# A second cross attention: output products in halves, the next batch's first key ropes in heads four and six

## The chip, the cores and the metric

The kernel runs on one core of one Trainium2 chip. The metric is the time of one execution on the device in microseconds (us); lower is better. A core has TensorE (PE, matrix products; its weight loads are listed as PEld), VectorE (DVE), ScalarE (ACT), GpSimd (POOL) and SyncE (SP, which issues transfers). Each engine works through a queue of its own in program order, and the queues are tied together by semaphores alone. SBUF is the memory that the engines read, PSUM the one that TensorE writes, in eight banks.

## The reference, cut to what matters

The program is a decoder of six sublayers on 4 batches of 256 tokens of width 256. The fifth, the second cross attention, is the one that is touched:

```python
q = (draft_hidden @ Wq.T).reshape(bsz, draft_len, H, HD)          # 16 heads of 128
q = _rms_norm(q, q_norm_w).transpose(0, 2, 1, 3)
kv_in = jnp.concatenate([context_hidden, draft_hidden], axis=1)   # 256 context + 256 own tokens
k = (kv_in @ Wk.T).reshape(bsz, total_len, KVH, HD)               # 4 key heads
v = (kv_in @ Wv.T).reshape(bsz, total_len, KVH, HD).transpose(0, 2, 1, 3)
k = _rms_norm(k, k_norm_w).transpose(0, 2, 1, 3)
q = _rope(q, draft_position_ids)
k = _rope(k, full_position_ids)
scores = jnp.einsum('bhqd,bhkd->bhqk', q, k) * SCALE
probs = jax.nn.softmax(scores, axis=-1)
attn = jnp.einsum('bhqk,bhkd->bhqd', probs, v)
return attn @ Wo.T
```

Its result is added to x, and a layernorm follows (`x = _layernorm(x + ...)`), then a mixture of experts. All is float32.

## The kernel before, in words

The kernel is one program with a function per engine and sublayer; `cross2` is there once for each of PE, ACT, DVE and POOL. Each loops over the four batches b = 0 to 3. The order of work is written out by hand, and every wait is a semaphore count.

A batch has an **opening** and then 16 **heads**. Its 12 tiles of 128 rows and 512 columns are numbered n: keys 0 and 1 from the context, keys 2 and 3 from the batch's own tokens, and queries 4 to 11 (four groups of four heads, two token tiles each). Each tile goes through a chain: PE `project(n)` (L922), ACT copies it out of PSUM (L1444) and sums squares (`square`, L1463, four parts), DVE makes the rope's two products (`rope`, L1933 and L1939), POOL adds them (L2323; L2334 scales a key tile by its root), PE turns the tile (`turn(n)`, L937), and ACT copies it out (L1474). Roots of the sums of squares are Newton steps of tiny instructions, on DVE for key tiles 2 and 3, on POOL for the others (L2181 to L2196). Key tiles 0 and 1 of all batches but the first were projected earlier and lie in SBUF (`KC`).

The opening handles tiles up to 7 (`EARLY` is 8), the values (L946) and, for b > 0, the output products of the batch before (`output(m)`, L956, 16 heads each for two token tiles), whose results DVE adds to x (`add`, L1911). Tiles 8 to 11 are projected in heads 0, 2, 4, 6 and turned in heads 1, 3, 5, 7.

A head h on PE is `turn_p(h)` (L1043, the probabilities turned, two parts of m), `scores(h + 2)` (L1030) and `weigh(h)` (L1054, the probabilities times the values). On DVE it is, for both m, `bias(h + 1, m)` (row maximum L1960, bias L1962) and `inverse(h, m)` (L1969, L1971: the probabilities divided by their sum), then a copy of head h - 1's result (L1983). ACT makes the exponentials (`probs`, L1521) and copies the turned probabilities (L1536).

On top of that DVE has `rope(b, 8..11)` in heads 1, 3, 5, 7, the two `apply_norm` of the batch before (L1620) after head 3, and `rope(b + 1, 0)`, `rope(b + 1, 1)` after heads 12 and 13; ACT squares those two in heads 9 and 10. POOL builds the next batch's cosine and sine tables (L2224, L2227) after tile 11, and the layernorm roots `rstd_tile` (one column, L2181 to L2189) after tile 7.

## Time and profile before

| | |
|---|---|
| median of 3 runs | 1194.17 us (1192.51 to 1195.98) |
| the profiled execution, its own time | 1193.77 us |
| its span (first to last instruction) | 1191.8 us |
| PE busy in the span | 86% |
| DVE, ACT, POOL busy | 62%, 53%, 44% |
| chain that ended last, by engine | PE 44%, DVE 23%, ACT 7% |

Busy shares are averages over six sublayers. The second cross attention lies between about 530 and 1062 us of the span. In a timeline each row is a run of like instructions on one engine: its start, how long it lasts, engine, line, operation, operands, count, and in brackets how long the engine had been idle and what released it. The ends of matrix products are modelled, so the distance between two starts is the safer measure.

### The profile page before, as it was taken

To read this page: it belongs to the slowest core of one execution; us is meant where nothing else is said; L and a number is where in the kernel's file an instruction comes from. 1 tells how busy PE (TensorE), PEld (TensorE's weight loads), DVE (VectorE), ACT (ScalarE), POOL (GpSimd) and SP (SyncE) were. 2 spreads that over 40 slices of the span, in tenths; PEclk is the share of its full clock that TensorE was granted. 3 is DMA by queue.
4 is the path that set the end of the run, shared out by engine and by line. 5 is a ranking of instruction groups with operands and counts; after the bars stand their busy time and mean duration, and the time that the engine had idled before them with its cause. 6 is when DMAs were issued, how large, how long until landed. Compare 5 with 4: busy or idle time off the path is not lost.

```text
span 1191.8 us, 14636 instructions
## 1 busy us (share of the span) xinstructions
PE 1019.7 (86%) x4522; PEld 668.5 (56%) x4522; DVE 744.1 (62%) x1708; ACT 626.7 (53%) x1595; POOL 525.1 (44%) x726
## 2 busy tenths in 40 slices
PE   7789877876878899898899989988998899998880
PEld 2446555765444347553466746665666556664770
DVE  3689789894787113797477547655766566535334
ACT  6778779980545311435667356735675456510341
POOL 3988788890153831123424262325332433015342
PEclk9859888998887999998999989999999999998895
DMA  3133322231980000100000000000000000003983
GB/s 112 38 133 90 99 86 63 91 116 40 358 246 1 1 1 1 33 1 1 1 1 1 1 1 0 2 1 1 1 1 1 0 1 1 1 1 137 301 252 106
DMA packets 36764, 69.10 MB, mean 58 GB/s; under 512 B 3848, under 2 KB 21260, under 8 KB 35920
## 3 DMA queue, kind: packets, MB, share of 16 engines
q1 hardware_dynamic: 33856, 63.43, 16.8%
q0 software_dynamic: 2256, 4.21, 1.0%
q8 instruction: 37, 0.61, 0.2%
q10 hardware_dynamic: 576, 0.52, 0.1%
q14 instruction: 39, 0.32, 0.1%
HBM read 58.69 MB, written 17.72 MB: 64 GB/s over the span
## 4 chain that ended last, share of the span: by engine, by line
PE 44%; DVE 23%; ACT 7%; issue 7%; POOL 5%; DMA 2%; SPq 0%; ACTq 0%; POOLq 0%; DVEq 0%
PE psum L1030 6%; PE psum L1054 5%; PE psum L956 5%; PE psum L782 5%; PE psum L922 4%; DVE arena L1960 4%; DVE arena L1971 3%; PE psum L1043 3%; POOL arena L2279 3%; PE psum L1125 2%; ACT arena L1346 2%; PE psum L790 2%; DVE arena L1798 2%; DVE arena L1939 2%; DVE arena L1933 2%
## 5 line engine op out<-in xcount | busy, mean ns | idle before, releaser
L2279 POOL TENSOR_TENSOR arena<-arena 128x1024 f32<-128x1024 f32 x64 | 155.1, 2445 | 31.4 <-PE psum L615 18.5
L2323 POOL TENSOR_TENSOR arena<-arena 128x512 f32<-128x512 f32 x48 | 52.8, 1100 | 250.9 <-DVE arena L1939 250.6
L1960 DVE TENSOR_REDUCE arena<-psum 128x1 f32<-128x512 f32 x128 | 87.9, 687 | 63.5 <-PE psum L1030 63.4
L1054 PE MATMUL psum<-arena 128*128 128x256 f32 x512 | 122.2, 380 | 5.6 <-ACT arena L1536 5.6
L1030 PE MATMUL psum<-arena 128*128 128x512 f32 x256 | 125.3, 616 | 0.0
L1054 PEld LDWEIGHTS psum<-arena 128*128 128x128 f32 x512 | 96.3, 189 | 45.0 <-issue 26.9
L1536 ACT ACTIVATE arena<-psum 128x512 f32<-128x512 f32 x128 | 74.2, 598 | 60.5 <-PE psum L1043 58.7
L1521 ACT ACTIVATE arena<-psum,arena 128x512 f32<-128x512 f32 x128 | 98.6, 782 | 7.9 <-DVE arena L1962 7.8
L1759 DVE TENSOR_TENSOR_SCAN arena<-arena,psum 128x1024 f32<-128x1024 f32 x39 | 88.1, 2275 | 22.5 <-PE psum L635 18.7
L1933 DVE TENSOR_TENSOR arena<-arena 128x512 f32<-128x512 f32 x48 | 34.1, 709 | 92.6 <-issue 38.4
L1043 PE MATMUL psum<-arena 128*128 128x128 f32 x512 | 75.7, 278 | 16.4 <-DVE arena L1971 12.5
L1043 PEld LDWEIGHTS psum<-arena 128*128 128x128 f32 x512 | 58.1, 141 | 41.6 <-DVE arena L1971 23.7
L615 PE MATMUL psum<-arena 128*128 128x128 f32 x512 | 75.8, 302 | 5.1 <-POOL arena L2279 5.0
L1444 ACT ACTIVATE arena<-psum 128x512 f32<-128x512 f32 x42 | 25.1, 597 | 104.0 <-PE psum L922 104.0
L922 PE MATMUL psum<-arena 128*128 128x512 f32 x168 | 78.8, 592 | 0.0
L615 PEld LDWEIGHTS psum<-arena 128*128 128x128 f32 x512 | 66.9, 158 | 19.0 <-POOL arena L2279 10.8
L1971 DVE TENSOR_SCALAR arena<-arena 128x512 f32<-128x512 f32 x128 | 66.2, 517 | 4.6
L1285 ACT ACTIVATE arena<-arena 128x256 f32<-128x256 f32 x156 | 66.1, 497 | 0.6 <-PE psum L635 0.6
L1030 PEld LDWEIGHTS psum<-arena 128*128 128x128 f32 x256 | 46.2, 200 | 36.1 <-issue 36.1
L1346 ACT ACTIVATE arena<-psum,arena 128x256 f32<-128x256 f32 x64 | 29.9, 478 | 63.6 <-DVE arena L1784 63.6
L1759 DVE TENSOR_TENSOR_SCAN arena<-psum,arena 128x1024 f32<-128x1024 f32 x25 | 57.3, 2290 | 5.7 <-POOL arena L2279 2.2
L1463 ACT ACTIVATE arena<-arena 128x128 f32<-128x128 f32 x192 | 57.2, 310 | 0.8
(291 smaller groups left out, 2179.8 us busy)
## 6 DMA issues: line engine op xcount, KB each, us to landing
arena<-bc_rows SPq DMA_DIRECT2D x64, 256.0 KB, 3.2
arena<-experts_of SPq DMA_DIRECT2D x31, 384.0 KB, 4.2
experts_of<-in_moe SPq DMA_DIRECT2D x3, 2048.0 KB, 23.6
arena<-in_attn SPq DMA_DIRECT2D x1, 5408.0 KB, 25.0
rows_of<-arena SPq DMA_DIRECT2D x1, 3983.5 KB, 43.0
arena<-in_ffn SPq DMA_DIRECT2D x1, 3136.0 KB, 10.2
arena<-in_in SPq DMA_DIRECT2D x4, 512.0 KB, 5.8
arena<-in_ctx SPq DMA_DIRECT2D x1, 2048.0 KB, 9.6
```

Source lines behind the costliest of these rows:

```text
L615: mm = pe.matmul(y_at(j, t), HC[:, it % 3, j * HALF + t * P:j * HALF + (t + 1) * P], ident, start=False, stop=(st == NS - 1), is_transpose ...
L922: mm = pe.matmul(bank(7 if n >= EARLY else 6 + (n + (b > 0)) % 2), src[:, k, i * P:(i + 1) * P], w[:, k, lo:lo + 512], start=(k == 0), sto ...
L1030: mm = pe.matmul(bank(2 * (h % 2) + m), QTR[:, h, m * P:(m + 1) * P], KTR[:, h // 4, :], start=True, stop=True)
L1043: mm = pe.transpose(psum[:, 4 + m, kt * P:(kt + 1) * P], PR5[:, h % 2, m, kt * P:(kt + 1) * P], ident)
L1054: mm = pe.matmul(psum[:, 6, 0:L], v[:, (h // 4) * HD:(h // 4 + 1) * HD], PT5[:, kt, :], start=(kt == 0), stop=(kt == KT - 1))
L1285: e = act.activation(TB[i % 2][:, t, :], DTUT[:, k % 2, t, :], ACT.Copy, scale=BT[:, 4 * (k // 2) + t, st:st + 1])
L1521: act.activation(PR5[:, h % 2, m, :], bank(2 * (h % 2) + m), ACT.Exp, scale=q_rs[:, c:c + 1], bias=nbias[:, g % 4:g % 4 + 1], accum_out=ps ...
L1536: act.activation(PT5[:, :, m * P:(m + 1) * P], bank(4 + m).rearrange("p (k n) -> p k n", k=KT), ACT.Copy).then_inc(S["pt5_copied"], 1)
L1759: dve.tensor_tensor_scan(H[:, it % 3, :], decay, term, 0.0, ALU.mult, ALU.add).then_inc(S["h_ready"], 1)
L1960: step(dve.tensor_reduce(nmax[:, g % 4:g % 4 + 1], bank(2 * (h % 2) + m), AX.X, ALU.max, negate=True))
L1971: dve.tensor_scalar(PR5[:, h % 2, m, :], PR5[:, h % 2, m, :], rinv[:, g % 4:g % 4 + 1], None, ALU.mult)\
L2279: pool.tensor_tensor(HC[:, it % 3, :].rearrange("p (m t) -> p m t", m=2), H[:, it % 3, :].rearrange("p (m t) -> p m t", m=2), CB[:, it % 4 ...
```

## The change

- Each `output(m)` is cut into two halves of eight heads. The opening of a batch b > 0 is written in another order: `turn(0)` and `turn(1)` come first, then projections, output halves and turns alternate.
- `project(2)` of the next batch moves from the opening into head 15 of the batch before, ahead of `turn_p(15)`.
- `turn(6)` and `turn(7)` move from in front of `scores(0)` to behind `scores(0)` and `scores(1)`, in all batches; ACT's copies of them move likewise.
- `rope(b + 1, 0)` and `rope(b + 1, 1)` move from heads 12 and 13 to heads 4 and 6 of DVE, into two buffers of their own (`RTK`); their squares on ACT move from heads 9 and 10 to heads 4 and 6. `rope_place(b, n)` gives a tile's place in the new order.
- `add` moves from tiles 2 and 3 to tiles 4 and 6, `apply_norm` from head 3 to head 12, `rstd_tile` from tile 7 to tile 11.
- The tables are built in two parts: keys 0 and 1 after tile 8, the rest after tile 11. POOL also scales both early key tiles after tile 11.

```diff
@@ -56,6 +56,15 @@
 FILLS = 2 * (B - 1) * CTXT_TILES
+def rope_place(b, n):
+    if b > 0 and n < CTXT_TILES:
+        return rope_place(b - 1, 9 + n) + 1
+    first = n if b == 0 else 14 + 12 * (b - 1) + n - 2
+    return first + (min(max(n - 9, 0), 2) if b + 1 < B else 0)
...
+        RTK = view((m6.at - 2 * 512, 2 * 512)).rearrange("p (i n) -> p i n", i=2)
...
+        def turned(b, n):
+            return RTK[:, n, :] if b > 0 and n < CTXT_TILES else RT1[:, n % 2, :]
...
-                    def project(n):
+                    def project(n, b=b):
...
-                        pe.wait_ge(S["rope_sum"], g + 1)
+                        pe.wait_ge(S["rope_sum"], rope_place(b, n) + 1)
...
                             mm = pe.transpose(psum[:, 7 if n >= EARLY else 4 + n % 2, h * P:(h + 1) * P],
-                                              RT1[:, n % 2, h * P:(h + 1) * P], ident)
+                                              turned(b, n)[:, h * P:(h + 1) * P], ident)
...
-                    def output(m):
-                        if m == 0:
+                    def output(m, half=None):
+                        if m == 0 and half != 1:
                             pe.wait_ge(S["at_copied"], QH * b)
                             pe.wait_ge(S["p5_ready"], 2 * QH * b)
-                        for h in range(QH):
+                        for h in range(QH) if half is None else range(half * QH // 2, (half + 1) * QH // 2):
                             mm = pe.matmul(psum[:, m + 2 * (b == B), 0:D], AT[:, h, m * P:(m + 1) * P], woT[:, h, :],
                                            start=(h == 0), stop=(h == QH - 1))
-                        mm.then_inc(S["out_ps"], 1)
+                        if half != 0:
+                            mm.then_inc(S["out_ps"], 1)
...
                         values(1)
                         turn(5)
                         project(7)
-                        turn(6)
-                        turn(7)
                     else:
-                        project(2)
-                        output(0)
                         turn(0)
+                        turn(1)
                         project(3)
-                        turn(1)
-                        output(1)
+                        output(0, 0)
+                        project(4)
+                        output(0, 1)
                         turn(2)
-                        project(4)
+                        project(5)
+                        output(1, 0)
                         turn(3)
-                        project(5)
+                        project(6)
+                        output(1, 1)
+                        turn(4)
                         values(2)
+                        project(7)
+                        turn(5)
                         values(3)
-                        turn(4)
-                        project(6)
-                        turn(5)
-                        project(7)
-                        turn(6)
-                        turn(7)
...
-                        if h == 0:
+                        if b > 0 and h == 0:
+                            pe.wait_ge(S["x_added"], 4 * NT + 2 * b)
+                        if b == 0 and h < 2:
+                            pe.wait_ge(S["v_copied"], KT)
+                        if b > 0 and h == 1:
                             pe.wait_ge(S["v_copied"], KT + CTXT_TILES * b)
-                            if b > 0:
-                                pe.wait_ge(S["x_added"], 4 * NT + 2 * b)
...
                     scores(0)
+                    turn(6)
                     scores(1)
+                    turn(7)
                     for h in range(QH):
+                        if h == QH - 1 and b + 1 < B:
+                            project(2, b + 1)
                         turn_p(h)
...
                             if n == 6:
                                 values(0, 2)
                                 values(1, 3)
-                            turn(n - 1)
+                            if n < 7:
+                                turn(n - 1)
                         values(2, 0)
                         values(3, 1)
                     else:
@@ -1503,13 +1522,12 @@
                         turn(0)
                         for n in range(3, EARLY):
                             project(n)
+                            if n == EARLY - 1:
+                                values(0, 2)
                             square(b, n)
-                            if n == 6:
-                                values(0, 2)
-                                values(1, 3)
                             turn(n - 2)
-                        turn(EARLY - 2)
-                    turn(EARLY - 1)
+                        values(1, 3)
+                    turn(EARLY - 2)
...
                     probs(0)
+                    turn(EARLY - 1)
...
-                        if h in (9, 10) and b + 1 < B:
-                            square(b + 1, h - 9)
+                        if h in (4, 6) and b + 1 < B:
+                            square(b + 1, h // 2 - 2)
...
-                        dve.wait_ge(S["table_ready"], b + 1)
+                        dve.wait_ge(S["table_ready"], 2 * b + 1 if b > 0 and n < CTXT_TILES else 2 * b + 2)
...
-                        if g >= 2:
-                            dve.wait_ge(S["tr_ps"], g - 1)
-                        dve.tensor_tensor(RT1[:, n % 2, :].rearrange("p (h d) -> p h d", h=4),
+                        if b > 0 and n < CTXT_TILES:
+                            dve.wait_ge(S["tr_ps"], 12 * (b - 1) + n + 1)
+                        elif g >= 2:
+                            dve.wait_ge(S["tr_ps"], g - 3 if n < 4 and b > 0 else g - 1)
+                        dve.tensor_tensor(out,
                                           raw5.rearrange("p (h d) -> p h d", h=4),
...
-                        if b > 0 and n in (2, 3):
-                            add(2 * (b - 1) + n - 2)
+                        if b > 0 and n in (4, 6):
+                            add(2 * (b - 1) + n // 2 - 2)
...
                         if h % 2 == 1 and EARLY + h // 2 < 12:
                             rope(b, EARLY + h // 2)
-                        if h == 3 and b > 0:
+                        if h == 12 and b > 0:
                             apply_norm(5, 2 * b - 2)
                             apply_norm(5, 2 * b - 1)
-                        if h in (12, 13) and b + 1 < B:
-                            rope(b + 1, h - 12)
+                        if h in (4, 6) and b + 1 < B:
+                            rope(b + 1, h // 2 - 2)
...
-            def tables(b):
+            def tables(b, part):
...
-                pool.wait_ge(S["sines_ready"], 3)
-                step(table(KCOS, KSIN, attn["k_w"], attn["k_w_swap"], 0, KT))
-                table(QCOS, QSIN, attn["q_w"], attn["q_w_swap"], CTXT_TILES, 2).then_inc(S["table_ready"], 1)
+                if part == 0:
+                    pool.wait_ge(S["sines_ready"], 3)
+                    last = table(KCOS[:, 0:2, :], KSIN[:, 0:2, :], attn["k_w"], attn["k_w_swap"], 0, CTXT_TILES)
+                else:
+                    step(table(KCOS[:, 2:, :], KSIN[:, 2:, :], attn["k_w"], attn["k_w_swap"], CTXT_TILES, KT - CTXT_TILES))
+                    last = table(QCOS, QSIN, attn["q_w"], attn["q_w_swap"], CTXT_TILES, 2)
+                last.then_inc(S["table_ready"], 1)
...
+                def rope_sum(b, n):
+                    at = rope_place(b, n)
+                    pool.wait_ge(S["t1_ready"], 3 * (at + 1))
+                    pool.tensor_tensor(turned(b, n), turned(b, n), RT2, ALU.add).then_inc(S["rope_sum"], 1)
+                def scale_key(b, n):
+                    pool.wait_ge(S["rope_sum"], rope_place(b, n) + 1)
+                    k3 = turned(b, n).rearrange("p (h d) -> p h d", h=KVH)
+                    pool.tensor_tensor(k3, k3, k_rs[:, KVH * n:KVH * (n + 1)].unsqueeze(2).broadcast_to([P, KVH, HD]),
+                                       ALU.mult).then_inc(S["k_scaled"], 1)
...
                 for b in range(B):
-                    for n in range(12):
-                        g = 12 * b + n
-                        pool.wait_ge(S["t1_ready"], 3 * (g + 1))
-                        pool.tensor_tensor(RT1[:, n % 2, :], RT1[:, n % 2, :], RT2, ALU.add).then_inc(S["rope_sum"], 1)
+                    for n in range(0 if b == 0 else CTXT_TILES, 12):
+                        rope_sum(b, n)
...
+                            pool.wait_ge(S["krs_ready"], n + 1 if b == 0 else CTXT_TILES * (b + 1) + n - 1)
+                            scale_key(b, n)
                         elif n % 2 == 1:
...
-                        if n == 11 and b + 1 < B:
-                            tables(b + 1)
-                        if n == EARLY - 1 and b > 0:
+                        if b + 1 < B:
+                            if n == 8:
+                                tables(b + 1, 0)
+                            if n in (9, 10):
+                                rope_sum(b + 1, n - 9)
+                            if n == 11:
+                                tables(b + 1, 1)
+                                pool.wait_ge(S["ss_ready"], 4 * (rope_place(b + 1, 1) + 1))
+                                keys = slice(0, CTXT_TILES * KVH)
+                                step(inverse_root(k_rs[:, keys], k_ss[:, keys], 1.0 / HD, RMS_EPS))
+                                scale_key(b + 1, 0)
+                                scale_key(b + 1, 1)
+                        if n == 11 and b > 0:
                             rstd_tile(5, 2 * b - 2)
                             rstd_tile(5, 2 * b - 1)
```

The opening of batch 1 on PE, before: the last `weigh` of batch 0 (L1054), then `project(2)` (L922), `output(0)` (L956), and so on to the turns 6 and 7 (L937, eight transposes in one row) and the first scores (L1030).

```order
L1054 MATMUL psum<-arena 128x256 x4
L922 MATMUL psum<-arena 128x512 x2
L956 MATMUL psum<-arena 128x256 x16
L937 MATMUL psum<-arena 128x128 x4
L922 MATMUL psum<-arena 128x512 x2
L937 MATMUL psum<-arena 128x128 x4
L956 MATMUL psum<-arena 128x256 x16
...
L937 MATMUL psum<-arena 128x128 x4
L922 MATMUL psum<-arena 128x512 x2
L937 MATMUL psum<-arena 128x128 x8
L1030 MATMUL psum<-arena 128x512 x4
```

The same place in the changed program, from its head 15: L935 is `project`, L950 `turn`, L969 `output`, L959 `values`, L1043 `scores`, L1056 `turn_p`, L1067 `weigh`.

```order
L935 MATMUL psum<-arena 128x512 x2
L1056 MATMUL psum<-arena 128x128 x8
L1067 MATMUL psum<-arena 128x256 x4
L950 MATMUL psum<-arena 128x128 x8
L935 MATMUL psum<-arena 128x512 x2
L969 MATMUL psum<-arena 128x256 x8
...
L950 MATMUL psum<-arena 128x128 x4
L959 MATMUL psum<-arena 128x512 x2
L1043 MATMUL psum<-arena 128x512 x2
L950 MATMUL psum<-arena 128x128 x4
L1043 MATMUL psum<-arena 128x512 x2
L950 MATMUL psum<-arena 128x128 x4
```

One projection now stands ahead of the last `turn_p`, and the last two turns stand behind scores. The amount of work is the same.

POOL after tile 11 of batch 1, before: the tables of batch 2 (a pair of 512 columns, a pair of 256), and then nothing until the next batch's first rope sum (L2323).

```order
L2342 TENSOR_SCALAR arena<-arena 128x8
L2224 TENSOR_TENSOR arena<-arena 128x512
L2227 TENSOR_TENSOR arena<-arena 128x512
L2224 TENSOR_TENSOR arena<-arena 128x256
L2227 TENSOR_TENSOR arena<-arena 128x256
L2323 TENSOR_TENSOR arena<-arena 128x512
```

In the changed program L2368 is the query root's last step, L2246 and L2249 the tables, L2203 a root's first step, L2354 the key scaling; the roots of one column at the end are `rstd_tile`.

```order
L2368 TENSOR_SCALAR arena<-arena 128x8
L2246 TENSOR_TENSOR arena<-arena 128x256
L2249 TENSOR_TENSOR arena<-arena 128x256
L2246 TENSOR_TENSOR arena<-arena 128x256
L2249 TENSOR_TENSOR arena<-arena 128x256
L2203 TENSOR_SCALAR arena<-arena 128x8
...
L2354 TENSOR_TENSOR arena<-arena 128x512 x2
L2203 TENSOR_SCALAR arena<-arena 128x1
...
L2211 TENSOR_SCALAR arena<-arena 128x1
L2349 TENSOR_TENSOR arena<-arena 128x512
```

A key root, two scalings and two layernorm roots now stand between the tables and the next batch.

## Rows read from the trace of the kernel before

**Rows 1.** Timeline of PE, end of batch 1 and opening of batch 2.
```profile
791.91 2.00 PE L1054 MATMUL psum<-arena 128*128 128x256 f32 x8 [0.71 <-ACT arena L1536]
793.75 1.88 PE L922 MATMUL psum<-arena 128*128 128x512 f32 x4
795.47 7.09 PE L956 MATMUL psum<-arena 128*128 128x256 f32 x32
802.40 0.60 PE L937 MATMUL psum<-arena 128*128 128x128 f32 x4
...
826.48 0.66 PE L937 MATMUL psum<-arena 128*128 128x128 f32 x4 [2.17 <-POOL arena L2323]
828.86 1.12 PE L937 MATMUL psum<-arena 128*128 128x128 f32 x4 [1.73 <-POOL arena L2323]
829.77 4.61 PE L1030 MATMUL psum<-arena 128*128 128x512 f32 x8
...
836.98 1.88 PE L1030 MATMUL psum<-arena 128*128 128x512 f32 x4
```

**Rows 2.** Timeline of PE, the same two ends of the opening of batch 1.
```profile
665.99 2.00 PE L1054 MATMUL psum<-arena 128*128 128x256 f32 x8 [0.71 <-ACT arena L1536]
...
712.65 1.88 PE L1030 MATMUL psum<-arena 128*128 128x512 f32 x4
```

**Rows 3.** Windows: stretch, length, busy time by engine, then PE's granted clock.
```profile
828.00:832.00 4.00, 3.14 (x7) 1.93 (x8) 0.21 (x1) 0.91 (x2) 3.09 (x12) 0.57 0.00 0
```

**Rows 4.** Timeline of ACT, opening of batch 2: copies of tiles 2, 7 and turned 5, 6.
```profile
795.66 0.60 ACT L1444 ACTIVATE arena<-psum 128x512 f32<-128x512 f32 x1 [3.81 <-PE psum L922]
...
825.44 0.60 ACT L1444 ACTIVATE arena<-psum 128x512 f32<-128x512 f32 x1
...
827.25 1.06 ACT L1474 ACTIVATE arena<-psum 128x512 f32<-128x512 f32 x2
```

**Rows 5.** Timeline of PE, first scores and scores(2) of batch 0.
```profile
581.55 3.60 PE L1030 MATMUL psum<-arena 128*128 128x512 f32 x8
...
587.75 1.88 PE L1030 MATMUL psum<-arena 128*128 128x512 f32 x4
```

**Rows 6.** Timeline of PE, turn_p of heads 4, 13 and 14 of batch 2.
```profile
859.80 0.66 PE L1043 MATMUL psum<-arena 128*128 128x128 f32 x4 [0.73 <-DVE arena L1971]
...
905.36 0.66 PE L1043 MATMUL psum<-arena 128*128 128x128 f32 x4 [0.22 <-DVE arena L1971]
...
911.28 0.66 PE L1043 MATMUL psum<-arena 128*128 128x128 f32 x4 [1.38 <-DVE arena L1971]
```

**Rows 7.** Timeline of DVE, batch 2: apply_norm after head 3, heads 5, 12, 13.
```profile
855.46 1.50 DVE L1620 TENSOR_SCALAR arena<-arena 128x256 f32<-128x256 f32 x2
...
861.36 0.69 DVE L1960 TENSOR_REDUCE arena<-psum 128x1 f32<-128x512 f32 x1 [1.28 <-PE psum L1030]
...
900.77 0.68 DVE L1933 TENSOR_TENSOR arena<-arena 128x512 f32<-128x512 f32 x1
...
902.14 0.69 DVE L1960 TENSOR_REDUCE arena<-psum 128x1 f32<-128x512 f32 x1
...
910.02 1.21 DVE L1971 TENSOR_SCALAR arena<-arena 128x512 f32<-128x512 f32 x1
```

**Rows 8.** Timeline of POOL: layernorm roots of batch 2's opening, root and tables after tile 11.
```profile
833.63 0.19 POOL L2181 TENSOR_SCALAR arena<-arena 128x1 f32<-128x1 f32 x1
...
837.46 0.19 POOL L2181 TENSOR_SCALAR arena<-arena 128x1 f32<-128x1 f32 x1
...
881.15 0.20 POOL L2181 TENSOR_SCALAR arena<-arena 128x8 f32<-128x8 f32 x1 [1.11 <-ACT arena L1463]
...
886.21 1.44 POOL L2224 TENSOR_TENSOR arena<-arena 128x512 f32<-128x512 f32 x1
...
889.09 0.74 POOL L2224 TENSOR_TENSOR arena<-arena 128x256 f32<-128x256 f32 x1
...
909.85 1.09 POOL L2323 TENSOR_TENSOR arena<-arena 128x512 f32<-128x512 f32 x1
```

25 lines of the change are left out of this document (9 added, 16 removed).

## The prediction

> **What bounds the kernel now.** I read the shares of busy time first, then the chain that ended last: PE leads both, and in the second cross attention it is nearly always at work. So a stretch there is worth what PE's queue loses in waits, and I read its timeline for starts that come later than the work ahead of them allows. The reader is to see two kinds. (1) In each opening with b > 0 PE waits 2.17 us for turn(6) and 1.73 for turn(7), both for POOL's rope sum [rows 1]; the first scores behind them then run at a granted clock of 0.57 over 828 to 832 us [rows 3]. This is half speed (1.2 of 2.4 GHz) for most of that stretch, after PE had done two turns in some 4 us. (2) In the heads PE waits for DVE's L1971: 0.73 in head 4, 0.22 in head 13, 1.38 in head 14 [rows 6]. The other batches look the same, but batch 0 has no apply_norm and batch 3 no ropes for a next batch.
>
> **The openings.** I measure from the start of the last weigh to the start of scores(2), both of which the change keeps. Before: 836.98 - 791.91 = 45.07 us for batch 2 [rows 1], 712.65 - 665.99 = 46.66 for batch 1 [rows 2]; for batch 3 I take their mean, 45.9. The sum is 137.6.
>
> Now the new order, in starts after the weigh. Costs, start to start [rows 1]: weigh 1.84, projection 1.72, a whole output 6.93 (a half 3.47), turn 0.43; a values tile is a projection by its shape. So turn(0) 1.84, turn(1) 2.27, project(3) 2.7, output(0,0) 4.4, project(4) 7.9, output(0,1) 9.6, turn(2) 13.1, project(5) 13.5, output(1,0) 15.2, turn(3) 18.7, project(6) 19.1, output(1,1) 20.9, turn(4) 24.3, values(2) 24.8, project(7) 26.5, turn(5) 28.2, values(3) 28.6, end 30.4. I find no wait in it: turns 0 and 1 were roped in heads 4 and 6, tile 2 has ten microseconds for its chain, tile 5 is projected by 15.2 and turned at 28.2.
>
> scores(0) waits for ACT's copy of turn(5). Project(7) ends at 28.2 and its copy 0.8 later (793.75 + 1.72 ends at 795.47, the copy at 796.26) [rows 1, 4]. Behind it stand a values copy, four squares and turn(5)'s copy: from a tile's copy to the next turn's copy 1.8 [rows 4], the values copy about 0.5, the turn's own 0.5 (two in 1.06) [rows 4]. 28.4 + 1.8 + 0.5 + 0.6 = 31.4 with its signal, so PE waits 1.0.
>
> From scores(0) to scores(2) batch 0 takes 587.75 - 581.55 = 6.2 us at full clock [rows 5], bound by maximum, exponential and division. Now turn(6) and turn(7) lie in between, 0.9 together, and I charge them in full: 31.4 + 7.1 = 38.5. Project(2), ahead of the last turn_p, adds 1.72 that the weigh's start now carries. After: 40.2. Gains 6.5, 4.9 and 5.7: **17.1**. Of this some 1 to 2.5 an opening is the half clock that I expect to go.
>
> **Start of batch 0.** Its scores(0) now waits for all values, copied by ACT after four squares, instead of turn(7). That costs little, but ACT's copy of turn(7) falls behind the first exponentials, and turn_p(0) waits for it: I take **+0.8**, bounds 0 and 2 (a whole copy, two exponentials and turn_p's wait).
>
> **The heads.** A rope takes DVE 902.14 - 900.77 = 1.37 us. The gap on DVE where it now goes is 1.28 in head 5, ahead of L1960 [rows 7]; one like it follows in head 6. In those heads PE also has a projection, and both ropes are charged 0. Without this cover they would cost 1.37 each. Taken away:
> - apply_norm after head 3 (1.50 on DVE [rows 7]): the wait of 0.73 [rows 6], three batches: -2.2; with the small wait ahead of it I take -2.8.
> - ropes and key scalings around heads 13 and 14: 0.22 + 1.38 [rows 6], three batches: -4.8. The 1.38 is not the rope alone. DVE's L1971 took 1.21 instead of 0.49 while POOL's L2323 ran from 909.85 to 910.94 [rows 7, 8].
>
> Added:
> - the first tables (two operations of 0.74 [rows 8]) now run beside DVE's head 2 and hold up one L1971 by about 0.5: three batches, +1.5.
> - two key scalings, back to back, now meet DVE's heads 10 and 11, where a head without a projection is no longer than DVE's own loop: by the 0.72 above and a smaller one, 0.9; three batches, +2.7.
> - apply_norm after head 12 in batch 3, in place of nothing: DVE 1.50, as the rope there cost 0.22: +0.4.
> - **the late roots**, batches 1 and 2. apply_norm at head 12 waits for POOL's rstd_tile, which now stands last. POOL ends the query root at 886.21; four table operations of 0.74 and their gaps 3.2; the key root as the query root, 886.21 - 881.15 = 5.1; two scalings 2.2; then two layernorm roots of 837.46 - 833.63 = 3.8 each [rows 8]. That gives 900.5 and 904.3. DVE is through head 12 at 900.77 [rows 7], some 0.9 later with the scalings; it applies the first tile and stands for the second until 904.3, and head 13 starts on DVE at 905.0. Where it started at 902.14 PE lost only 0.22, so PE now loses 905.0 - 902.3 = 2.7: twice, +5.4. Behind it stand all of DVE's maxima and divisions, for which PE waits.
>
> Bounds of the last term: 0.5 a batch if the roots run 20% faster, 4.5 if they run as the slowest instances among them. Heads together: -2.8 - 4.8 + 1.5 + 2.7 + 0.4 + 5.4 = **+2.4**.
>
> One rule bears on these sums. The Trainium skill, page "SBUF — State Buffer", section "Who interferes with whom", says that VectorE (with two inputs in SBUF, or in a two-port mode) and GpSimd take a shared port pair in turn, the first holding it for its whole instruction while the other is blocked fully. The L1971 above agrees: 1.21 us, ending 0.29 after POOL's operation. By the rule the moved ropes (two inputs in SBUF) and POOL's small steps add up rather than overlap, which the third rival takes further.
>
> **Sum.** 1193.8 - 17.1 + 0.8 + 2.4 = 1179.9 us, against the profiled execution's own time; the median of the runs lies 0.4 above it. I say **1180**, 1.2% faster.
>
> **The rivals.**
> 1. The clock still falls, in the openings or behind the wait at head 13. For it: openings keep about 3 us of waits in 38. Against it: they are apart, with busy stretches between. From scores(0) to scores(2) batch 2 took 7.2 at half clock and batch 0 6.2; batch 1's opening took 1.6 more than batch 2's. With 1 to 2.5 in five places: 1187.
> 2. The late roots are hidden and the openings flow better, as turn(5)'s copy comes in time: -5.4 and -3: 1172.
> 3. POOL falls far behind (the slower side). Between head 8 and the second root POOL runs 33 tiny steps (15 of the key root, 18 of the layernorm roots). The query root's 16 took 5.1, 0.32 each, beside DVE [rows 8]. If each step had to wait for a whole L1971 of 0.49, the last root would come 16 us later, PE would stand in head 13 in batches 1 and 2, and the time would be 1212. Against it: the 5.1 was measured beside the same DVE work. It decides from 8.8 us a batch more than my 2.7. The page's rule is what would do it.
> 4. The ropes in heads 4 and 6 don't fit, as POOL's query root stands ahead of their sums: 1.37 x 6 = 8.2: 1188.
> 5. The wait only moves: turn(5)'s copy or the chain behind scores(0) takes back all that turn(6) and turn(7) lost, and it ends at 1194.
>
> **How the numbers follow.** My forecast 0.62, for it alone 1176 to 1184; rival 1 0.12, rival 2 0.12, rival 3 0.04, rival 4 0.07, rival 5 0.03. The range 1172 to 1188 holds the forecast and rivals 1, 2 and 4 about their middles, and leaves out the others and the tails of these, under 2 in 10. Within 0.3% (3.6 us), which is about what a measurement of this kernel can tell from no change, lies only rival 5: 0.03. Slower is rival 3, 0.04; faster 0.93.
>
> **What the new profile would show.** No long wait ahead of turn(6) and turn(7), a wait near 1.0 ahead of scores(0) released by ACT's L1474 copy, granted clock 1.00 throughout the openings, and 40 us from the last weigh to scores(2). No wait in head 4. In batches 1 and 2 one wait of 2 to 4 us in head 13, with DVE idle before its second apply_norm and POOL as releaser; none in batch 3. The prediction is wrong if the clock row stays near 0.5 in an opening, if DVE waits for POOL in heads 4 to 6, or if head 12's wait is far from 2.7.

## The result, and the profile after

| | before | changed |
|---|---|---|
| median | 1192.8 us (1191.57 to 1195.98, 5 runs) | 1172.71 us (1171.16 to 1174.62, 5 runs) |
| ratio | | 0.9818, 95% interval 0.98 to 0.9836 |
| the profiled execution's own time | 1193.77 us | 1172.24 us |
| its span, mean granted clock | 1191.8 us, 0.928 | 1170.3 us, 0.936 |

The kernel became 20.1 us faster in the medians and 21.5 us in the two profiled executions. Forecast were 13.9 against the profiled one, so 1172.7 lies at the lower edge of the range of 1172 to 1188 and outside the 1176 to 1184 that the forecast kept for itself. PE stays the busiest engine. Line numbers have moved: in the changed kernel `project` is L935, `turn` L950, values L959, `output` L969, `scores` L1043, `turn_p` L1056, `weigh` L1067; on ACT the copies are L1462 (projection), L1497 (values) and L1492 (turned tile); on DVE `apply_norm` is L1639, row maximum L1982, division L1993; on POOL the rope sum is L2349, the key scaling L2354.

The page's busy times and the shares of the chain that ended last:

```profile
PE 1010.0 (86%) x4522; PEld 665.3 (57%) x4522; DVE 743.4 (64%) x1708; ACT 626.3 (54%) x1595; POOL 527.4 (45%) x734
...
PE 37%; DVE 18%; POOL 7%; issue 7%; ACT 6%; DMA 4%; SPq 0%; POOLq 0%; ACTq 0%; DVEq 0%
```

**The openings.** The timeline of PE over batch 2's opening, which answers to [rows 1]:

```profile
787.24 2.00 PE L1067 MATMUL psum<-arena 128*128 128x256 f32 x8 [0.74 <-ACT arena L1555]
789.08 1.03 PE L950 MATMUL psum<-arena 128*128 128x128 f32 x8
789.95 1.89 PE L935 MATMUL psum<-arena 128*128 128x512 f32 x4
791.67 3.63 PE L969 MATMUL psum<-arena 128*128 128x256 f32 x16
...
818.51 1.96 PE L1043 MATMUL psum<-arena 128*128 128x512 f32 x4 [0.75 <-ACT arena L1492]
820.30 0.60 PE L950 MATMUL psum<-arena 128*128 128x128 f32 x4
...
823.75 0.66 PE L1056 MATMUL psum<-arena 128*128 128x128 f32 x4 [0.69 <-ACT arena L1492]
824.73 0.66 PE L1056 MATMUL psum<-arena 128*128 128x128 f32 x4 [0.32 <-DVE arena L1993]
825.22 1.88 PE L1043 MATMUL psum<-arena 128*128 128x512 f32 x4
```

The waits of 2.17 and 1.73 ahead of turn(6) and turn(7) are gone. `scores(0)` starts 31.27 us after the weigh and waits 0.75 for ACT's copy of turn(5); two short waits stand ahead of `turn_p(0)`. From the weigh to `scores(2)` it is 825.22 - 787.24 = 37.98, and 37.98 in batches 1 and 3 too. With the 1.72 of `project(2)`, now in head 15 of the batch before, that is 39.70, against 46.66, 45.07 and 46.05 of before: 18.7 less in all. The windows round the first scores, for [rows 3]; the granted clock is the third value from the right:

```profile
816.00:820.00 4.00, 3.25 (x9) 1.25 (x8) 1.65 (x4) 2.85 (x12) 1.90 (x5) 1.00 0.00 0
820.00:824.00 4.00, 3.31 (x16) 1.78 (x15) 3.42 (x11) 2.71 (x6) 2.67 (x13) 1.00 0.01 2
```

The clock is full, 2.4 GHz, where it was 0.57. ACT's timeline, for [rows 4]: turn(5)'s copy ends at 818.37, just ahead of `scores(0)`.

```profile
817.78 0.59 ACT L1492 ACTIVATE arena<-psum 128x512 f32<-128x512 f32 x1
```

**Batch 0.** PE's timeline, for [rows 5], and the table load of the first exponential on ACT:

```profile
581.51 1.99 PE L1043 MATMUL psum<-arena 128*128 128x512 f32 x4 [2.96 <-ACT arena L1497]
...
588.04 0.66 PE L1056 MATMUL psum<-arena 128*128 128x128 f32 x4 [1.96 <-ACT arena L1492]
...
589.40 1.88 PE L1043 MATMUL psum<-arena 128*128 128x512 f32 x4
```

```profile
584.58 1.28 ACT L1539 ACT_TABLE_LOAD   x1
```

From `project(7)` to `scores(2)` the stretch went from 11.88 to 12.74 us. ACT's copy of turn(7) now stands behind the table load and the first exponentials, and `turn_p(0)` waits 1.96 for it.

**The heads.** From `scores(2)` to the last weigh of a batch, `project(2)`'s 1.72 taken off where it is now inside:

| batch | before | changed | difference |
|---|---|---|---|
| 0 | 78.24 | 77.69 | -0.55 |
| 1, 2 | 79.26 | 78.73 | -0.53 each |
| 3 | 77.03 | 76.00 | -1.03 |

That is 2.6 less in all. PE's `turn_p` with waits in heads 2, 10, 11 and 13 of batch 2, and ahead of the last the scores that head 13's first maximum reads, for [rows 6]. Head 4 has no wait.

```profile
836.23 0.66 PE L1056 MATMUL psum<-arena 128*128 128x128 f32 x4 [0.47 <-DVE arena L1993]
...
879.13 0.66 PE L1056 MATMUL psum<-arena 128*128 128x128 f32 x4 [0.46 <-DVE arena L1993]
...
884.48 0.66 PE L1056 MATMUL psum<-arena 128*128 128x128 f32 x4 [0.80 <-DVE arena L1993]
...
889.46 1.88 PE L1043 MATMUL psum<-arena 128*128 128x512 f32 x4
...
894.51 0.66 PE L1056 MATMUL psum<-arena 128*128 128x128 f32 x4 [0.73 <-DVE arena L1993]
```

DVE in batch 2, for [rows 7]: a rope in head 4 with the next head's maximum right behind it, the stretched division of head 11, the two `apply_norm` and head 13's first maximum. Then POOL, for [rows 8]: tile 11's rope sum, the two key scalings, and the first and the last step of the two layernorm roots.

```profile
847.56 0.68 DVE L1955 TENSOR_TENSOR arena<-arena 128x512 f32<-128x512 f32 x1
...
848.92 0.69 DVE L1982 TENSOR_REDUCE arena<-psum 128x1 f32<-128x512 f32 x1
...
883.26 1.16 DVE L1993 TENSOR_SCALAR arena<-arena 128x512 f32<-128x512 f32 x1
...
889.15 0.41 DVE L1639 TENSOR_SCALAR arena<-arena 128x256 f32<-128x256 f32 x1
...
891.26 0.41 DVE L1639 TENSOR_SCALAR arena<-arena 128x256 f32<-128x256 f32 x1 [1.70 <-POOL arena L2211]
891.58 0.68 DVE L1982 TENSOR_REDUCE arena<-psum 128x1 f32<-128x512 f32 x1
```

```profile
866.50 1.09 POOL L2349 TENSOR_TENSOR arena<-arena 128x512 f32<-128x512 f32 x1 [5.11 <-DVE arena L1961]
...
881.87 2.27 POOL L2354 TENSOR_TENSOR arena<-arena 128x512 f32<-128x512 f32 x2
884.22 0.25 POOL L2203 TENSOR_SCALAR arena<-arena 128x1 f32<-128x1 f32 x1
...
890.96 0.26 POOL L2211 TENSOR_SCALAR arena<-arena 128x1 f32<-128x1 f32 x1
```

DVE does stand for POOL's last root, as forecast, but for 1.70 us, and PE's wait behind it is 0.73, not 2.7.

**The account.** The forecast had 7.6 us too little gain against the profiled executions: 1.6 of it in the openings, 5.0 in the heads, and 1.0 outside both: batch 0's project(7) starts 0.8 later, and the stretch behind the last weigh is 1.8 shorter (150.7 us for 152.5). No edit touches either. In the 14 profiles of this document that stretch runs from 150.4 to 153.0 and that start from 574.4 to 579.1, so differences of this size lie in their spread.

### The profile page after: what moved, and what is told of

It is laid out like the page before. It is cut to its first block, busy times and chain, and to the rows that moved or that the text cites. A ratio compares the mean times of both kernels' runs of the same rounds, so it can differ in the third digit from the quotient of the medians.

```text
span 1170.3 us, 14644 instructions
## 1 busy us (share of the span) xinstructions
PE 1010.0 (86%) x4522; PEld 665.3 (57%) x4522; DVE 743.4 (64%) x1708; ACT 626.3 (54%) x1595; POOL 527.4 (45%) x734
## 4 chain that ended last, share of the span: by engine, by line
PE 37%; DVE 18%; POOL 7%; issue 7%; ACT 6%; DMA 4%; SPq 0%; POOLq 0%; ACTq 0%; DVEq 0%
PE psum L1067 6%; PE psum L1043 5%; PE psum L969 5%; PE psum L795 5%; PE psum L935 5%; DMA rows_to<-arena 3%; DVE arena L1982 2%; PE psum L1056 2%; ACT arena L1363 2%; PE psum L803 2%; DVE arena L1993 2%; POOL arena L2305 2%; DVE arena L1817 2%; POOL rows_of L2398 1%; DVE arena L1984 1%
## 5 line engine op out<-in xcount | busy, mean ns | idle before, releaser
L2349 POOL TENSOR_TENSOR arena<-arena 128x512 f32<-128x512 f32 x48 | 53.5, 1115 | 235.6 <-DVE arena L1961 235.0
L1067 PE MATMUL psum<-arena 128*128 128x256 f32 x512 | 122.2, 380 | 5.7 <-ACT arena L1555 5.7
L1043 PE MATMUL psum<-arena 128*128 128x512 f32 x256 | 120.8, 594 | 5.2 <-ACT arena L1497 3.0
L1067 PEld LDWEIGHTS psum<-arena 128*128 128x128 f32 x512 | 96.4, 189 | 45.0 <-issue 26.9
L1982 DVE TENSOR_REDUCE arena<-psum 128x1 f32<-128x512 f32 x128 | 87.8, 686 | 52.3 <-PE psum L1043 52.1
L1056 PE MATMUL psum<-arena 128*128 128x128 f32 x512 | 75.4, 278 | 13.4 <-DVE arena L1993 7.8
L1056 PEld LDWEIGHTS psum<-arena 128*128 128x128 f32 x512 | 58.1, 141 | 37.1 <-DVE arena L1993 19.7
L935 PE MATMUL psum<-arena 128*128 128x512 f32 x168 | 78.8, 592 | 0.0
L628 PEld LDWEIGHTS psum<-arena 128*128 128x128 f32 x512 | 66.6, 157 | 18.9 <-issue 10.6
L1993 DVE TENSOR_SCALAR arena<-arena 128x512 f32<-128x512 f32 x128 | 65.6, 513 | 4.6
L1462 ACT ACTIVATE arena<-psum 128x512 f32<-128x512 f32 x42 | 25.1, 597 | 79.6 <-PE psum L935 79.6
L1043 PEld LDWEIGHTS psum<-arena 128*128 128x128 f32 x256 | 43.5, 190 | 39.2 <-issue 35.4
L969 PE MATMUL psum<-arena 128*128 128x256 f32 x256 | 57.9, 379 | 0.5 <-ACT arena L1189 0.5
```

Of the source, the lines that this page charges most:

```text
L628: mm = pe.matmul(y_at(j, t), HC[:, it % 3, j * HALF + t * P:j * HALF + (t + 1) * P], ident, start=False, stop=(st == NS - 1), is_transpose ...
L935: mm = pe.matmul(bank(7 if n >= EARLY else 6 + (n + (b > 0)) % 2), src[:, k, i * P:(i + 1) * P], w[:, k, lo:lo + 512], start=(k == 0), sto ...
L969: mm = pe.matmul(psum[:, m + 2 * (b == B), 0:D], AT[:, h, m * P:(m + 1) * P], woT[:, h, :], start=(h == 0), stop=(h == QH - 1))
L1043: mm = pe.matmul(bank(2 * (h % 2) + m), QTR[:, h, m * P:(m + 1) * P], KTR[:, h // 4, :], start=True, stop=True)
L1056: mm = pe.transpose(psum[:, 4 + m, kt * P:(kt + 1) * P], PR5[:, h % 2, m, kt * P:(kt + 1) * P], ident)
L1067: mm = pe.matmul(psum[:, 6, 0:L], v[:, (h // 4) * HD:(h // 4 + 1) * HD], PT5[:, kt, :], start=(kt == 0), stop=(kt == KT - 1))
```

## Experiments

A ratio of one run set to the kernel before is known to some 2 to 4 us here, so one edit's effect is read from the profile, from its stretch in each batch, and the ratio is given for the whole. "Opening" is the last weigh to `scores(2)` (37.98 in the changed kernel), "heads" the rest (79.41 in batch 0, 80.45 in batches 1 and 2, 76.00 in batch 3, with `project(2)` in it). Where not said otherwise, an edit is against the changed kernel.

**1. The layernorm roots ahead of the next batch's tables** (`roots_early`).

```diff
+                        if n == 11 and b > 0:
+                            rstd_tile(5, 2 * b - 2)
+                            rstd_tile(5, 2 * b - 1)
                         if b + 1 < B:
...
-                        if n == 11 and b > 0:
-                            rstd_tile(5, 2 * b - 2)
-                            rstd_tile(5, 2 * b - 1)
```

> The changed kernel with one edit: POOL takes the two layernorm roots right behind the query root of tile 11, ahead of the tables, the key root and the key scalings. Theory A (the late roots cost 0.73 to 1.1 us a batch, what PE waits in head 13 of batches 1 and 2 in the changed kernel's trace, because DVE would have idled some of that time anyway): DVE no longer stands ahead of its second apply_norm, the wait of 0.73 in head 13 falls to at most 0.3, the stretch from scores(2) to the last weigh in batches 1 and 2 goes from 80.45 to about 79.8, and the time falls by 1 to 2 us, which a timing hardly sees. Theory B (the late roots cost what the prediction put down, 2.7 us a batch): minus 5.4 us. The key scalings, 7 us later, still come well before turn(0) and should cost nothing.

Measured: 1175.11 us, ratio 0.9827 (0.9798 to 0.9857). Heads of batches 1 and 2: 79.85, that is 0.60 less each; batch 3 unchanged (75.98). DVE's two `apply_norm` now stand back to back, but POOL's two key scalings have moved beside them, and they take 2.12 us together, 1.08 and 1.12 where each took 0.41. Waits of 1.02 and 0.61 us remain in heads 11 and 13, where I expected at most 0.3 in head 13:

```profile
892.27 2.12 DVE L1639 TENSOR_SCALAR arena<-arena 128x256 f32<-128x256 f32 x2
```

```profile
892.16 2.09 POOL L2354 TENSOR_TENSOR arena<-arena 128x512 f32<-128x512 f32 x2
```

```profile
887.60 0.66 PE L1056 MATMUL psum<-arena 128*128 128x128 f32 x4 [1.02 <-DVE arena L1993]
...
897.23 0.66 PE L1056 MATMUL psum<-arena 128*128 128x128 f32 x4 [0.61 <-DVE arena L1993]
```

So moving the roots brings 0.6 a batch, 1.2 in all. That is not their whole price, since the new place has one of its own. The price is seen within the changed kernel: batch 0 has every other part of the change, but no `apply_norm` and no layernorm roots, and its heads take 79.41 where batches 1 and 2 take 80.45. The 1.04 lie in head 13. From weigh(12) to weigh(13) batch 0 takes 4.48 us and batch 2 takes 5.54:

```profile
655.38 1.90 PE L1067 MATMUL psum<-arena 128*128 128x256 f32 x8
...
659.86 1.90 PE L1067 MATMUL psum<-arena 128*128 128x256 f32 x8
...
891.18 1.90 PE L1067 MATMUL psum<-arena 128*128 128x256 f32 x8
...
896.72 1.90 PE L1067 MATMUL psum<-arena 128*128 128x256 f32 x8
```

Batch 3, whose `apply_norm` stands there too but finds its roots ready, also takes 4.48. So the late roots cost 1.04 a batch, 2.1 in all. The total of this run isn't lower: in its profile batch 0's opening fell to half clock (14.94 for 12.74, last section), and 4.0 us more lie outside the openings and heads.

**2. Turn(6) and turn(7) back in front of the scores, for b > 0** (`turns_first`).

```diff
+                    if b > 0:
+                        turn(6)
+                        turn(7)
                     scores(0)
-                    turn(6)
+                    if b == 0:
+                        turn(6)
                     scores(1)
-                    turn(7)
+                    if b == 0:
+                        turn(7)
...
```

> The changed kernel with turn(6) and turn(7) of batches 1 to 3 put back in front of scores(0), and ACT's copy of turn(7) back in front of the first exponentials. Theory A (the place of the two turns behind scores carries a good part of the gain, since tile 7's chain of ACT, DVE and POOL needs 3 us after its projection): project(7) ends at 28.2 after the weigh, turn(7) can't start before its rope sum at 31.6, one values tile hides half of it, PE waits 1 to 1.5 us ahead of turn(7), and an opening becomes 1 to 2 us longer (37.98 to 39 to 40); 3 to 6 us in all. Theory B (the new order of projections and output halves carries nearly all of it): under 0.5 us an opening. Theory C (the wait brings the half clock back): a granted clock near 0.5 in the windows behind it and 3 us or more an opening, 9 us in all.

Measured: 1176.34 us, ratio 0.9827 (0.9794 to 0.9861); openings 38.37, only 0.39 more each, at full clock. One wait of 0.72 for POOL's sum stands ahead of turn(7):

```profile
823.90 0.66 PE L950 MATMUL psum<-arena 128*128 128x128 f32 x4 [0.72 <-POOL arena L2357]
```

In the new order the place of the two turns is worth 1.2 us in all. My own theory, 1 to 2 an opening, missed. What ended the waits of [rows 1] should then be the order ahead of them, which experiment 4 tests.

**3. The turns alone, on the kernel before** (`turns_alone`).

```diff
-                        turn(6)
-                        turn(7)
...
                     scores(0)
+                    if b > 0:
+                        turn(6)
                     scores(1)
+                    if b > 0:
+                        turn(7)
...
```

> The kernel before with one part of the change alone: in batches 1 to 3 turn(6) and turn(7) stand behind scores(0) and scores(1), and ACT copies turn(7) behind the first exponentials. Theory A (the two parts share the gain): scores(0) then waits for ACT's copy of turn(5), about 3.5 us behind project(7)'s end instead of 5.6 before, and the half clock may stay or go; an opening falls from 45 to 47 to about 42.5 to 44, 6 to 10 us in all. Theory B (the turns' place does nothing without the new order, as tile 6 and 7 are projected just as late): within 1 us an opening. Theory C (the place of the turns alone gives the whole 18.7 us that the three openings gained).

Measured: 1192.11 us, ratio 0.9975 (0.9959 to 0.9991). The openings are 44.46, 44.45 and 45.70: 3.2 less in all, 2.2 of it in the first. PE's `scores(0)` of batch 2 (L1028 in this kernel) and a window of batch 1:

```profile
828.43 3.59 PE L1028 MATMUL psum<-arena 128*128 128x512 f32 x4 [3.66 <-ACT arena L1476]
```

```profile
704.00:708.00 4.00, 3.26 (x6) 1.45 (x7) 1.42 (x5) 0.59 (x3) 2.78 (x10) 0.68 0.02 4
```

`scores(0)` takes over the wait, 3.66 us for ACT's copy, and the clock still falls (0.68, 0.57 and 0.50 in the lowest window of the three openings). Here the wait did little but move: this is theory B, except in the first opening.

**4. The order alone, on the kernel before** (`order_alone`): turns, projections and output halves as in the changed opening, but `project(2)` first in it, turn(6) and turn(7) ahead of the scores, and ropes, tables, `apply_norm` and roots as before.

```diff
...
                         project(2)
-                        output(0)
                         turn(0)
-                        project(3)
                         turn(1)
-                        output(1)
-                        turn(2)
+                        project(3)
+                        output(0, 0)
                         project(4)
-                        turn(3)
+                        output(0, 1)
+                        turn(2)
                         project(5)
-                        values(2)
-                        values(3)
-                        turn(4)
+                        output(1, 0)
+                        turn(3)
                         project(6)
-                        turn(5)
+                        output(1, 1)
+                        turn(4)
+                        values(2)
                         project(7)
+                        turn(5)
+                        values(3)
...
```

> The kernel before with the opening's new order alone: turns 0 and 1 first (behind project(2), which stays in the opening), output products in halves between the projections, additions with tiles 4 and 6, ACT's copies to match. Turns 6 and 7 stay in front of scores(0); the ropes, the tables, apply_norm and the layernorm roots stay where they were. Theory A (the order carries the gain of the openings, since tile 5 and with it POOL's query root of 5 us come 6 us earlier): an opening of 38.4 + 1.7 = 40.1 us instead of 45 to 46.7, no granted clock under 1.00 in them, 17 of the 20 us. Theory B (it needs the early ropes or the turns behind scores as well): 42 us or more an opening, under 10 us in all.

Measured: 1178.22 us, ratio 0.9848 (0.9833 to 0.9863). The three openings are 40.09 each, 17.5 less in all, at full clock. The heads of batches 1 to 3 are those of before (79.24, batch 3 77.03). Batch 0's take 79.90 for 78.24: in this profile the clock fell to half for 3.4 us at weigh(14). PE of batch 2; in this kernel L1057 is `weigh`, L937 `turn`, L1033 `scores`, L922 `project`, L946 values:

```profile
789.01 2.00 PE L1057 MATMUL psum<-arena 128*128 128x256 f32 x8 [0.71 <-ACT arena L1539]
...
822.40 0.66 PE L937 MATMUL psum<-arena 128*128 128x128 f32 x4 [0.71 <-POOL arena L2326]
822.90 3.60 PE L1033 MATMUL psum<-arena 128*128 128x512 f32 x8
829.10 1.88 PE L1033 MATMUL psum<-arena 128*128 128x512 f32 x4
```

So the order carries nearly the whole change. By order I mean all that this edit holds: the projections spread out on PE, the outputs in halves (1.1, experiment 5), the later additions on DVE and ACT's copies in the order to match. Only the halves were run apart. How the order does it is read from the traces, from what lies between a tile's projection and its turn. In the kernel before, tile 7 was projected last, from 822.43 to 824.15, and behind it PE had only the two turns that wait for its chain. A window of that time (ACT's busy time is the fourth), the rope of tile 7 on DVE, and the sums of tiles 6 and 7 on POOL:

```profile
824.00:828.00 4.00, 0.97 (x5) 0.42 (x4) 1.77 (x4) 3.97 (x16) 2.31 (x6) 1.00 0.00 0
```

```profile
826.12 0.85 DVE L1933 TENSOR_TENSOR arena<-arena 128x512 f32<-128x512 f32 x1 [1.87 <-issue]
```

```profile
825.33 1.09 POOL L2323 TENSOR_TENSOR arena<-arena 128x512 f32<-128x512 f32 x1
...
827.72 1.09 POOL L2323 TENSOR_TENSOR arena<-arena 128x512 f32<-128x512 f32 x1 [1.29 <-DVE arena L1939]
```

ACT is busy throughout, with two values copies (1.06 us) and the copy of turned tile 5 ahead, and copies tile 7 only from 825.44, 1.3 us after its projection [rows 4]; then came rope, sum and turn, 4.7 us from the projection's end to turn(7) at 828.86 [rows 1]. PE had 0.97 us of work in that window. (Tile 6's rope was over at 824.26; its sum started 1.07 later, behind the last steps of the query root on POOL. Tile 7's rope came after its copy and not after that root, so the root explains no more than this 1.07: theory A had the number right and its reason mostly wrong.) Now the end of this run's order on PE, and tile 7's rope on DVE:

```profile
817.21 1.88 PE L922 MATMUL psum<-arena 128*128 128x512 f32 x4
...
819.37 1.89 PE L946 MATMUL psum<-arena 128*128 128x512 f32 x4
```

```profile
819.81 0.69 DVE L1936 TENSOR_TENSOR arena<-arena 128x512 f32<-128x512 f32 x1 [1.64 <-ACT arena L1447]
```

Tile 6 is projected 7.3 us ahead of tile 7, where it was 2.2, and its chain is over in time. Behind tile 7 stand turn(5), values(3) and turn(6), 2.7 us with their gaps; and its chain takes 3.5 us from the projection's end at 818.93 to the turn at 822.40, since ACT copies it without delay. So 3.90 of waits (2.17 and 1.73 [rows 1]) become 0.71, which is 3.2 of the 5.0 gained in this batch. The first scores to `scores(2)` take 6.20 at full clock for 7.21 (1.0), and turn(7), at half clock before, 0.50 to the next start for 0.91 (0.4).

**5. Outputs undivided** (`outputs_whole`).

```diff
                         project(3)
-                        output(0, 0)
+                        output(0)
                         project(4)
-                        output(0, 1)
                         turn(2)
                         project(5)
-                        output(1, 0)
+                        output(1)
...
-                        output(1, 1)
```

> The changed kernel with the output products whole, each in the place of its first half. Theory A (the halves matter little: what counts is that projections come early): project(4) to project(6) still come in time, the opening stays within 0.5 us of 37.98; the whole within 1.5 us. Theory B (the halves pay by spreading the projections): project(4) ends at 13.1 and project(5) follows 0.4 behind, but project(6) can't start before its bank is free of tile 4's copy, and turn(2) to turn(4) wait for POOL; 1 to 3 us an opening.

Measured: 1175.34 us, ratio 0.9825 (0.9797 to 0.9852); openings 38.34, 0.36 more each. The halves are worth 1.1 us in all.

**6. Project(2) first in the opening again** (`project2_back`).

```diff
+                        project(2)
                         turn(0)
...
-                        if h == QH - 1 and b + 1 < B:
-                            project(2, b + 1)
```

> The changed kernel with project(2) back in the opening, in front of turn(0). Theory A (the move into head 15 is neutral, as both waits ahead of weigh, 0.69 and 0.74, stand behind a turn_p wherever the projection goes): the stretch of heads becomes 1.7 shorter, the opening 1.7 longer, 0 in all within 0.3 us a batch. Theory B (it fills a wait of head 15): up to 0.7 us a batch, 2 us in all, slower.

Measured: 1172.01 us, ratio 0.9814 (0.9782 to 0.9845). Opening 39.70 and heads 78.73 make 118.43, as 37.98 and 80.45 do. The move is worth nothing.

**7. ACT's copy of turn(5) ahead of tile 7's squares** (`copy5`).

```diff
+                            if n == EARLY - 1:
+                                turn(n - 2)
                             square(b, n)
-                            turn(n - 2)
+                            if n < EARLY - 1:
+                                turn(n - 2)
```

> The changed kernel with ACT's copy of turn(5) ahead of tile 7's squares in the openings of batches 1 to 3. Theory A (scores(0) waits only for that copy, and the exponentials behind it are not held up elsewhere): the wait of 0.75 ahead of scores(0) goes, about 0.8 to 0.9 us an opening, 2.5 us in all. Theory B (the wait moves: the squares come later, DVE's maximum for head 0 still waits for tile 7's rope, and turn_p(0) takes back what scores(0) gained): the opening stays at 37.98 within 0.2 us.

Measured: 1169.93 us (1168.44 to 1170.43), ratio 0.979 (0.9767 to 0.9812); openings 36.99, 0.99 less each. No wait stands ahead of `scores(0)`:

```profile
814.89 1.88 PE L1043 MATMUL psum<-arena 128*128 128x512 f32 x4
```

Four squares on ACT, which nobody waits for at once, stood ahead of the copy that PE waits for.

**8. Batch 0 in its old order** (`batch0_old`).

```diff
+                    if b == 0:
+                        turn(6)
+                        turn(7)
                     scores(0)
-                    turn(6)
+                    if b > 0:
+                        turn(6)
                     scores(1)
-                    turn(7)
+                    if b > 0:
+                        turn(7)
...
```

> The changed kernel with batch 0 alone as before: turn(6) and turn(7) in front of scores(0), ACT's copies in the old order. Theory A (the new place costs batch 0 about 0.9 us, as from the start of project(7) to scores(2) it went from 11.88 to 12.74 us, because the load of the exponential's table of 1.28 us now stands between ACT's copy of turn(6) and the first exponential): that stretch goes back to about 11.9, and the time falls by some 0.9 us, which only the profile can show. Theory B (the 0.86 has to do with something ahead of it): the stretch stays near 12.7.

Measured: 1171.8 us (1170.91 to 1171.89), ratio 0.9802 (0.9779 to 0.9825); batch 0's opening is 11.88 again, the others 37.99.

**9. `apply_norm` after head 3 again, its roots in the opening** (`norm_head3`).

```diff
-                        if h == 12 and b > 0:
+                        if h == 3 and b > 0:
                             apply_norm(5, 2 * b - 2)
...
-                        if n == 11 and b > 0:
+                        if n == EARLY - 1 and b > 0:
                             rstd_tile(5, 2 * b - 2)
```

> The changed kernel with the two apply_norm back behind head 3 and their roots back behind tile 7 on POOL. Theory A (apply_norm behind head 3 costs what the trace before showed, 0.7 to 1.1 us a batch, behind head 12 it costs 0.73 with the late roots): the wait of 0.7 to 0.9 us in head 4 comes back and the one in head 13 goes; the stretch from scores(2) to the last weigh stays within 0.5 us of 80.45, and the time within 1 us. Theory B (the place of apply_norm is worth the 2.7 us a batch that the prediction charged it with in batches 1 and 2): minus 3 us or more.

Measured: 1172.05 us, ratio 0.9809 (0.9785 to 0.9832). Heads of batches 1 and 2 are 80.41, of batch 3 77.02, 1.02 more than 76.00. Waits of 0.19 and 0.73 stand in head 4 again, none in head 13:

```profile
846.14 0.66 PE L1056 MATMUL psum<-arena 128*128 128x128 f32 x4 [0.73 <-DVE arena L1993]
```

In batch 3, where no late root stands ahead of it, `apply_norm` in head 12 costs nothing; in batches 1 and 2 what is saved in head 4 comes back in head 13, which agrees with the 1.04 of experiment 1.

**10. The ropes back in heads 12 and 13** (`ropes_back`, with the early roots of experiment 1, against which it is read).

```diff
-                        if h in (4, 6) and b + 1 < B:
-                            rope(b + 1, h // 2 - 2)
+                        if h in (12, 13) and b + 1 < B:
+                            rope(b + 1, h - 12)
...
```

> The kernel with early layernorm roots (roots_early), and in addition the two ropes of the next batch put back behind heads 12 and 13 on DVE, their squares behind heads 9 and 10 on ACT, and their rope sums, the key root and both scalings at the end of POOL's batch, back to back as in the changed kernel. To be held against roots_early. Theory A (the ropes are free in heads 4 and 6 and cost PE directly in heads 12 to 14, where DVE's loop sets the pace): the stretch from scores(2) to the last weigh becomes 1.5 to 2.5 us longer in batches 0 to 2, 5 to 7 us in all, with PE waiting for L1993 in heads 13 and 14. Theory B (DVE has room there too, as its idle of 1.28 a head shows, and the 1.38 was only POOL's scaling that blocked it): under 0.7 us a batch, 2 us in all.

Measured: 1175.93 us, ratio 0.9843 (0.9805 to 0.9882); openings unchanged at 37.99. Heads of batch 0: 79.54 (0.13 more than in the changed kernel), of batches 1 and 2: 80.75 and 80.79, 0.9 more than 79.85. The ropes' place is worth about 2 us in all, well under the 5 to 7 of theory A, and nearly nothing in batch 0, where no `apply_norm` stands ahead of them. PE waits 1.02, 0.73 and 0.41 us in heads 11, 13 and 14 of batch 2.

**11 and 12. The edits of experiments 1, 7 and 8 together, and the changed kernel once more on the same chip** (`best`, `after_again`).

> The changed kernel with three edits joined: the layernorm roots ahead of the tables on POOL, batch 0's turns as before, ACT's copy of turn(5) ahead of tile 7's squares. Theory A (they add up, each as alone: 0.6 a batch twice, 0.9 once and never the half clock in batch 0, 1.0 an opening three times): 5 us under the changed kernel, 0.4%, openings of 36.99, batch 0 at 11.88. Theory B (they take from each other, as the roots ahead of the scalings put POOL's 512-wide work elsewhere): 3 us or less.

> The changed kernel itself, unaltered, as a measure beside best on one chip. Theory A (batch 0's opening now and then falls to the half clock, which costs 2.2 us in it): the runs spread over 4 us or more, from 1171 to 1177, and its own ratio lies near 0.982. Theory B (the spread comes from the transfers of the last sublayer): the profiled batch 0 stays at 12.74 and the spread is as wide in best.

Measured: 1170.79 us (1168.96 to 1171.73), ratio 0.9788 (0.9774 to 0.9803), against 1173.29 us (1170.89 to 1174.23), ratio 0.9811 (0.9797 to 0.9824). The three edits are 2.5 us faster in the medians, but the intervals overlap. In the profile the openings are 36.99, the heads of batches 1 and 2 79.85 and 79.87, so both edits add up to 4.2 us; batch 0 lost 1.7 to the clock in that profile.

## Why the prediction was wrong: its own steps

**Openings: the mechanism held, the size was 1.6 short.** Forecast were 31.4 to `scores(0)` with a wait of 1.0 for ACT, then 7.1 to `scores(2)`: 38.5. Measured were 31.27, a wait of 0.75, then 6.71: 37.98. I had charged turn(6) and turn(7) in full, 0.9, behind the first scores; they overlap in part with waits that are there anyway (0.69 and 0.32 ahead of `turn_p(0)`). Batch 3's opening before, put at 45.9, was 46.05. That the half clock went, in all three, was forecast and came. What I didn't say is that the order of the projections does it, with 17.5 of the 18.7 (experiment 4), while the moved turns bring 1.2 (2) and the halves 1.1 (5).

**Batch 0: +0.8 forecast, +0.86 measured.** The place was right (turn(7)'s copy behind the first exponentials), and experiment 8 gives the 0.86 back.

**Heads: +2.4 forecast, -2.6 measured. Here the prediction failed, in the term of the late roots.** Against the forecast, batch by batch:

| batch | forecast | measured | missed |
|---|---|---|---|
| 0: -1.6 + 0.5 + 0.9 | -0.2 | -0.55 | 0.35 |
| 1, 2: -0.9 - 1.6 + 0.5 + 0.9 + 2.7 | +1.6 | -0.53 | 2.1 each |
| 3: -0.9 + 0.4 | -0.5 | -1.03 | 0.5 |

The late roots were to cost 2.7 a batch and cost 1.04 (experiment 1, batch 0 beside batches 1 and 2). That is 1.7 of the 2.1. The rest is the 0.35 that batch 0 shows as well, and 0.1 for `apply_norm` out of head 3. So DVE did wait for POOL's last root, as forecast; the size of the term was wrong. Three things made the 2.7 too large:
- **Counted twice, 0.9.** The key scalings delay DVE's head 12 by about 0.9, and I had already charged PE for it (the +2.7 of three batches). Then I set the late start of head 13 against 902.3, the old time, as if PE hadn't been delayed with DVE. A delay must be measured against the schedule that the earlier terms have moved. In the trace those scores start at 889.46 and DVE could have taken them at about 890.5; it did at 891.58, 1.1 late.
- **The second `apply_norm` takes 0.3, not 0.7**: from 891.26 to the maximum at 891.58. I had used the distance for a pair with its fixed parts.
- **POOL's chain ended sooner, 0.6**: 24.7 us from tile 11's sum to the last step (866.50 to 891.22), for 25.3.

Together they leave 0.8 of the 2.7. PE's idle time ahead of `turn_p(13)` was 0.73, and head 13 became 1.06 longer than in batch 0. How far each of the three would go by itself is read from the trace and was not run apart.

In batch 3 `apply_norm` after head 12 was to cost 0.4 and cost nothing: experiment 9 finds 1.02 for the move where 0.9 - 0.4 was forecast. Since head 13 of batch 3 is no longer than that of batch 0, I read all of the 1.02 as the removal from head 3, put at 0.9. The first tables came out as forecast (0.47 at head 2 for 0.5). The two key scalings gave the wait of 0.80 in head 11, for my 0.9. The 0.46 in head 10 is not theirs: it ends at 879.13, and they start at 881.87. It stood there before as well:

```profile
891.55 0.66 PE L1043 MATMUL psum<-arena 128*128 128x128 f32 x4 [0.43 <-DVE arena L1971]
```

The ropes' own share of the 1.6 a batch that I took away around heads 13 and 14 was small in batch 0, 0.13 (experiment 10). DVE's L1993 took 1.16 for its usual 0.49 in head 11 beside POOL's L2354, as L1971 had taken 1.21 [rows 7], which fits the rule of the Trainium skill, page "SBUF — State Buffer", section "Who interferes with whom". The price of such a meeting could be carried from one place to the other.

**The rivals.** 1 (the clock still falls) didn't come about in the openings of batches 1 to 3 or behind head 13. 2 (late roots hidden, openings better) was near the mark in its number, but the roots were not hidden: of its 5.4 for the roots 3.3 came, of its 3 for the openings 1.6, and 2.7 came from other terms of the heads and from outside both, which it doesn't name. I gave it 0.12 since I believed my 2.7. 3 (POOL far behind) is out: beside DVE the key root's small steps ran at 0.31 apiece (877.16 to 881.87) and the layernorm roots' at 0.39 (884.22 to 891.22). 4 is out: the ropes fit, with the next maximum right behind one at 848.92 and no wait on PE. 5 is out for the change as a whole, but describes the turns alone on the kernel before, where the ratio is 0.9975.

## What to carry to other kernels

When PE waits for a tile at the end of a stretch, look at what PE does between that tile's first and second visit: here the last projections stood side by side with nothing behind them to cover a chain of 3.5 to 4.7 us, and spreading them between products that need no chain gave nine tenths of what the openings gained, half clock included. Moving the waiting instruction alone only moved the wait (it gave 3.2 us in three openings). When a sum has several delays in a row, set each against the times that the ones before have shifted, or the same delay is charged twice. And a copy that PE waits for belongs ahead of work that nobody waits for: one such swap took 1.0 us off each opening.
